# Chunk 1 of the long convolution: forward unit and products ahead of the routing choice, inverse ahead of the routing spread, spectrum unfolded on VectorE

**Profile.** One profiled execution on the slowest core, in us unless ns is written; L12 is line 12 of the kernel. 1 busy time (PEld: TensorE's weight loads), 2 busy tenths in 40 slices (PEclk: granted clock), 3 DMA queues, 4 the chain that ended last, 5 costly groups with the idle time before them and its releaser, 6 DMA issues.

```text
span 422.0 us, 4423 instructions
## 1 busy us (share of the span) xinstructions
PE 392.8 (93%) x1507; PEld 218.5 (52%) x1507; DVE 329.2 (78%) x673; ACT 195.4 (46%) x321; POOL 35.0 (8%) x50
## 2 busy tenths in 40 slices
PE   7785988899999999999999998999999999999993
PEld 3342656687966485354555543344644434444372
DVE  4899999998964995989988898698645872374586
ACT  3354669563156413636165464263058436334432
POOL 2123324211000000000000000000000000000002
PEclk9999899999999999999999999999999999999997
DMA  7400000040000000000000000000000000000001
GB/s 241 165 1 2 0 1 0 2 162 2 0 2 0 2 0 0 2 0 1 2 1 0 2 0 25 0 1 2 0 0 2 26 1 0 2 0 0 2 0 50
DMA packets 5031, 7.31 MB, mean 17 GB/s; under 512 B 913, under 2 KB 3858, under 8 KB 4882
## 3 DMA queue, kind: packets, MB, share of 16 engines
q1 hardware_dynamic: 4176, 5.13, 3.6%
q10 hardware_dynamic: 834, 1.91, 1.3%
HBM read 5.99 MB, written 1.05 MB: 17 GB/s over the span
## 4 chain that ended last, share of the span: by engine, by line
PE 67%; DVE 24%; ACT 3%; issue 2%; DMA 1%; POOL 1%; SPq 0%; POOLq 0%; DVEq 0%; ACTq 0%
PE ring L1386 23%; PE ring L1366 7%; PE ring L1381 4%; PE bankA L198 4%; DVE e2v L968 3%; PE ring L1368 3%; PE bankA L300 2%; PE timebank L300 2%; PE bankA L274 2%; PE specbank L274 2%; PE ring L1411 2%; PE ring L1404 2%; PE ring L1412 1%; PE ring L1406 1%; PE ring L1415 1%
## 5 line engine op out<-in xcount | busy, mean ns | idle before, releaser
L1386 PE MATMUL ring<-hm,wc 128*128 128x512 f32 (+1 forms) x252 | 108.6, 580 | 0.0
L1386 PEld LDWEIGHTS ring<-hm,wc 128*128 128x128 f32 x252 | 46.1, 190 | 61.0 <-issue 54.1
L1599 DVE SCALAR_TENSOR_TENSOR hm<-xtm,cst,h 128x512 f32<-128x512 bf16 x48 | 33.2, 747 | 2.1 <-ACT h L1503 2.1
L1515 ACT ACTIVATE gts<-ring 128x512 f32<-128x512 f32 (+1 forms) x18 | 9.9, 550 | 48.0 <-PE ring L1386 48.0
L1503 ACT ACTIVATE h<-ring,vec 128x512 f32<-128x512 f32 x32 | 21.7, 686 | 18.3 <-PE ring L1368 16.2
L198 PE MATMUL bankA<-wconv,h2w 128*128 128x256 f32 x128 | 30.0, 380 | 0.0
L198 PEld LDWEIGHTS bankA<-wconv,h2w 128*128 128x128 f32 x128 | 24.0, 191 | 3.3
L1366 PE MATMUL ring<-zs,wc 128*128 128x512 f32 x40 | 20.6, 597 | 2.0 <-DVE zs L1689 2.0
L1512 ACT ACTIVATE sps<-ring 128x512 f32<-128x512 f32 x16 | 9.6, 597 | 25.9 <-PE ring L1386 25.9
L1381 PE MATMUL ring<-hm,wc 64*128 64x512 f32 (+1 forms) x84 | 20.7, 571 | 0.4 <-DVE hm L1599 0.4
L1687 DVE SCALAR_TENSOR_TENSOR f2e<-hl,f2e 128x512 f32<-128x512 f32 (+1 forms) x9 | 5.7, 631 | 19.2 <-ACT hl L1549 19.1
(11 more groups left out here) (284 smaller groups left out, 818.6 us busy)
## 6 DMA issues: line engine op xcount, KB each, us to landing
wc<-in_w_c SPq DMA_DIRECT2D x1, 1664.0 KB, 7.2
out<-xall SPq DMA_DIRECT2D x8, 128.0 KB, 1.9
cst<-in_const ACTq DMA_DIRECT2D x1, 838.5 KB, 8.1
wc<-in_x_feat SPq DMA_DIRECT2D x1, 768.0 KB, 9.1
wc<-in_k_time ACTq DMA_DIRECT2D x1, 512.0 KB
bconv<-in_bcast SPq DMA_DIRECT2D x1, 512.0 KB, 9.7
wc<-in_x_feat ACTq DMA_DIRECT2D x1, 256.0 KB, 4.0
wa<-in_w_a SPq DMA_DIRECT2D x1, 256.0 KB, 4.0
```

The lines of the kernel that those rows point to most:

```text
L1386: ins = pe.matmul(dst[:, at], wc[:, w:w + P], hm[:, seat(j, made + g - 1), at], start=False, stop=(g == PAIRS - 1))
L1515: act.activation(dst[:, slot, at], src[:, at], ACT.Tanh, scale=0.5).then_inc(S["kept"], 1)
L1599: dve.scalar_tensor_tensor(hm[:, seat(j, k), :], picked, cst[:, C_EG + g:C_EG + g + 1], h[:, g, :], ALU.is_equal, ALU.mult).then_inc(S["hm ...
```

**Starting point.**

- time, median of 3: 423.88 us (423.80 to 424.86)
- the profiled execution: 423.85 us, span 422.0 us
- PE (TensorE matmul) busy: 392.8 us, 93%
- DVE (VectorE) busy: 329.2 us, 78%
- ACT (ScalarE) busy: 195.4 us, 46%
- chain that ended last: PE 67%, DVE 24%, ACT 3%, issue 2%
- PE busy, 120 to 130 / 130 to 140 / 140 to 150 / 150 to 160 us: 9.87 / 9.42 / 10.00 / 10.00
- DVE busy in the same stretches: 4.86 / 7.27 / 9.72 / 9.46
- PE in the chain at 120.55 us: transposes of chunk 0 / last projections of chunk 3: 0.63 / 1.72 us
- PE in the chain: forward(2, 0) / each of the six matmuls from f1a to halt: 1.73 / 0.86 us
- granted TensorE clock, 90 to 170 us: 1.00 of full speed

**Computes.**

```python
x = _silu(xc)
x_f = jnp.fft.rfft(x, n=n)
k_f = jnp.fft.rfft(k_ssm, n=n)
y = jnp.fft.irfft(x_f * k_f[None], n=n)[..., :Lq]
y = y * _silu(z)                       # D_skip is added first
return jnp.einsum('bhl,dh->bld', y, W_out)
...
logits = _gelu(xf @ w_r1 + b_r1) @ w_r2 + b_r2
top_p, top_i = jax.lax.top_k(jax.nn.softmax(logits, axis=-1), K)   # K = 2 of 8 experts
for _ in range(2):
    hidden = _gelu(jnp.einsum('tc,tch->th', ctx_e, w1) + b1)       # the two chosen experts
    ctrl = jnp.einsum('th,tho->to', hidden, w2) + b2
    ...                                                            # and a shared expert
    halt = jax.nn.sigmoid(_gelu(x_next @ w_h1 + b_h1) @ w_h2 + b_h2)
    refined = _gelu(x_next @ w_f1 + b_f1) @ w_f2 + b_f2
    integrated = integrated + halt * refined * integration_weight
```

**Modification.** Chunk 1 joins `UNFOLDED`. TensorE runs `forward(1, 1)` ahead of the routing network of chunk 0, and both inverses of chunk 1 after its logits and ahead of the spread; `forward(2, 0)` goes ahead of `f1a`. VectorE makes the products of (1, 1) ahead of the choice of experts (`pick`), gates chunk 1 right behind it, and makes the part for the next chunk (`products_late`) after the masks. The wait for the inverse of the chunk before now stands ahead of the sums.

```diff
-FOLDED, UNFOLDED = (2, 3), (2, 3)
+FOLDED, UNFOLDED = (2, 3), (1, 2, 3)
...
                 return
+            if c > 0 and c - 1 not in UNFOLDED:
+                dve.wait_ge(inv_done, CC * c)
             whole = now
             if c > 0:
                 whole = tt
...
                 turn(0)
                 last_pieces()
+                forward(1, 1)
                 route_hidden(0)
                 hiddens(0)
                 logits(0)
-                forward(1, 1)
+                inverse(1, 0)
+                inverse(1, 1)
                 spread(0)
                 beta(0)
                 pair(0, GATE)
-                inverse(1, 0)
-                inverse(1, 1)
+                forward(2, 0)
                 tail(0, "f1a")
                 tail(0, "f1b")
-                forward(2, 0)
                 tail(0, "h1")
                 tail(0, "f2")
                 tail(0, "halt")
...
+                products_now(dve, 1, 1, Xb)
                 pick(0)
+                gate(dve, 1, 0, Yb[0])
+                gate(dve, 1, 1, Yb[1])
                 choices(0)
                 masks_early(0)
                 masks_late(0)
-                products_now(dve, 1, 1, Xb)
+                products_late(dve, 1, 1, Xb)
                 post_beta(0)
                 post_gate(0)
                 post_last(0)
-                products_late(dve, 1, 1, Xb)
-                gate(dve, 1, 0, Yb[0])
-                gate(dve, 1, 1, Yb[1])
                 spectra(dve, 2, 0, Xb)
                 refine(0)
                 residual(dve, 1, Yb[0])
```

**Forecast.** TensorE was taken to set the pace from 120 to 163 us; waits of 1.33 + 1.8 + 1.2 = 4.3 us against 3.57 us saved made it about 0.8 us later: 424.7 us, range 423.1 to 426.0.

**After the run.** New time over old: 1.0077, so slower.

| | before | changed |
|---|---|---|
| time, median | 423.90 us (423.80 to 424.86) | 427.35 us (426.75 to 427.70) |
| ratio | | 1.0077, 95% interval 1.0060 to 1.0093 |
| profiled execution | 423.85 us | 427.46 us |

The change makes the kernel 3.45 us slower, 0.8%. The time lies outside the predicted range.

What follows compares the result with a forecast made beforehand.

Steps and rivals of the forecast that it cites:

- TensorE sets the pace there: From 120 to 163 us, chunk 0's transposes to the end of halt: the chain lies nearly all on TensorE.
- nothing behind the stretch gives or takes: Behind halt: the delay of about 0.8 us is not taken back, as TensorE is nearly without gaps there.
- The later start of the transposes: Chunk 0's transposes: two added VectorE operations ahead of its residual and norm start them 1.33 us later, at 121.9.
- The wait ahead of the inverse: After TensorE's logits, done at 133.7: it waits 1.8 us for VectorE's products, which end at 135.5.
- the halved inverse ends at 139.1: Chunk 1's inverse, halved from 7.14 us to save 3.57 us, ends at 139.1; the spread comes 6.7 us later.
- The wait for xn: Ahead of f1a: TensorE, done with the forward unit at 157.4, waits 1.2 us for xn, ready at 158.6.
- The six matmul passes from f1a to the end of halt: After xn is ready: six TensorE passes of 0.86 us each end halt at 163.8.

**Why the kernel got slower, and where the prediction was wrong.**

The change takes 3.57 us of matmuls from TensorE and makes TensorE wait 1.34 + 2.03 + 1.43 = 4.80 us more for VectorE; on top of that the granted clock fell to half in the second of these waits, which cost 1.54 us. "The inverse" is the inverse transform of chunk 1, which the change halves, and xn is the result of VectorE's control arithmetic, which f1a reads. The account, from where chunk 0's transposes started before to the end of halt:

| | us |
|---|---|
| transposes start later (120.55 to 121.89) | +1.34 |
| wait for the products of (1, 1) ahead of the inverse | +2.03 |
| the inverse, from 7.14 us to 3.57 us at full clock | -3.57 |
| first matmul of the inverse behind a wait | +0.24 |
| the inverse at half clock | +1.54 |
| wait for xn ahead of f1a | +1.43 |
| slower first matmuls of f1a and of f2 (1.10 for 0.86 us each) | +0.48 |
| sum; the end of halt moved by 3.55 us | +3.49 |

The main cause is the order, and the second is the clock. The forward and inverse transforms of chunk 1 were TensorE work that covered VectorE's latency at two places: the forward unit covered the choice of experts, and the inverse, behind the GATE pair, covered the control arithmetic up to xn. In the kernel before TensorE was busy for 16.6 + 7.1 = 23.8 us from the start of the spread to f1a, and VectorE had xn after 22.4 us. In the changed kernel TensorE has 16.6 + 1.7 = 18.4 us of work there and VectorE needs 19.7 us. The rows, first of the kernel before (start of the spread and of f1a in the chain of waits, xn in VectorE's timeline) and then of the changed one:

```profile
132.39 0.45 PE ring L1347 x8
...
156.18 0.86 PE ring L1404 x2
...
154.08 0.69 DVE L1681 SCALAR_TENSOR_TENSOR xn<-gts 128x512 f32<-128x512 f32 x1
```

```profile
141.17 0.24 PE ring L1349 x4
...
160.97 1.10 PE ring L1406 x2
...
160.13 0.69 DVE L1683 SCALAR_TENSOR_TENSOR xn<-gts 128x512 f32<-128x512 f32 x1
```

Three kernels split the 3.55 us. What is compared is the time from the start of chunk 0's transposes to the activation behind halt, 42.55 us before; the later start of the transposes, 1.34 us, is added where chunk 1 is unfolded. With the new order alone, chunk 1 folded as before and the clock never falling, it was 45.47 us, a loss of 2.92 us. With the unfolding added and the wait ahead of the inverse filled, so that the clock stayed up, it was 43.22 us, and the loss 0.67 + 1.34 = 2.01 us: in the new order the unfolding gives back 0.9 of its 3.57 us. With the wait left open the clock fell, it was 44.76 us, and the loss 2.21 + 1.34 = 3.55 us. The unfolding is no gain in the old order either: TensorE waited 3.64 us for xn right behind the inverse that had become 3.57 us shorter, and with the later start of the transposes that kernel lost 2.2 us in its trace. So each half of the change loses alone, and how much is put down to the order depends on which half is counted first. A saving on an engine that then only waits is no saving.

Step by step, as the prediction put it:

- That TensorE sets the pace there and that nothing behind the stretch gives or takes was right: the shift of 3.55 us at halt is 3.54 us in the last tail.
- The later start of the transposes, forecast at 1.33 us, was right (1.34 us). When the first batch's sums and differences were moved behind chunk 0's norm, they started at 120.36 us and the kernel took 425.78 us, 1.57 us less than the changed one.
- The wait ahead of the inverse, forecast at 1.8 us, was 2.03 us; the prediction had left out the hand-over of 0.14 us that stands between VectorE's last sum and the first matmul, though the transposes had shown it.
- **The step that failed is "the halved inverse ends at 139.1", which puts it at full speed behind the wait.** The sum took 3.57 us for it and it took 5.35 us, to 141.17 us. The granted clock fell to 0.50, its lower level, at the end of the 2.03 us wait. With two matmuls whose result nothing reads put into that wait, the clock stayed at 1.00 and the same inverse took 3.81 us: 1.54 us is the clock, 0.24 us the first matmul behind a wait. The prediction put the effect of a wait on the work behind it at nothing, without a reason: it added up the waits as if the matmuls behind them cost the same as without them. A second trace of the unaltered changed kernel showed the fall again, with 5.20 us.
- The wait for xn, forecast at 1.2 us, was 1.43 us. The six matmul passes from f1a to the end of halt, forecast at 5.16 us, took 5.65 us: f1a came behind a wait, and f2 now waits for the gelu of f1b, because forward(2, 0) no longer stands between them. In the list of waits of the changed kernel from 160 to 168 us (who waited for whom, us, times, longest) the weight load of f2 sat idle 0.8 us for it, which the kernel before does not show there:

```profile
PE ring L1406 <- DVE xn L1683: 1.4, 1, 1.4
...
PEld ring L1413 <- ACT hf L1544: 0.8, 1, 0.8
```

So the direction was right and the size was not: 0.8 us was forecast and 3.45 us measured. Of the difference the clock is 1.54 us, the slower first matmuls behind waits are 0.72 us, and the two waits that were taken too short are 0.5 us, all with the same sign. The forecast gave "no change" 0.52 and "slower" 0.32; the interval of the measured ratio, 1.0060 to 1.0093, lies clear of 1.

On the clock: the Trainium skill, page "TensorE: Matmul & The Clock Gate", section "What's actually happening", says that a gate sets the array's clock by how busy the engine has been lately, at one of two rates, and that its period does not start with the kernel, so that the moment of a change differs from run to run. The traces agree on both. The clock in the windows was 1.00 or 0.50, with mixed values only in windows that a change fell into, and in the two traces of the same changed kernel the fall came about 1.9 and 1.5 us after the last matmul. And the length of the wait alone does not decide: it fell behind waits of 2.03 us in both traces of the changed kernel, and stayed up in the one trace of each of two variants, behind 2.10 us where the first batch's sums were moved behind the norm and behind 3.64 us where the chunk was unfolded in the old order. By timed runs, filling that 2.10 us wait with such matmuls was worth about 1.7 us, so in most untraced runs of that kernel the clock probably fell; that is inferred from times and was not seen. What decides in a given execution stays open.

**What to carry to other kernels.**

Before moving or halving work on the busiest engine, ask what latency of another engine it covers where it stands: at each new place compare the work left on TensorE with the other engine's chain that must end by then. Cheaper work that exposes a wait gains only the part that the wait does not take back. And price a new wait of about 2 us on TensorE at more than its length: here one brought 0.24 us for the first matmul and, in both traces of the changed kernel, 1.54 and 1.39 us of half clock, while behind a wait of 2.10 us in another kernel's trace the clock stayed up. Two matmuls without use put into the wait kept the clock up in the one trace of each of two kernels. And when runs of one kernel lie in two groups 1 us apart, compare traces that started alike, or group with group, before reading a median of a few runs.

**What the runs showed of the hardware.**

- The clock fell to half in an idle time of only 2.03 us, in both traces of the changed kernel, before the matmuls went on (at about 135.6 us, with the inverse from 135.82 us, and at about 136.4 us, with the inverse from 136.94 us). It did not fall in the one trace with an idle time of 3.64 us, of the chunk unfolded in the old order, nor in the one with 2.10 us, of the first batch's sums moved. The waits of 1.47 and 1.43 us of the changed kernel were followed by clock 1.00.
- The first matmul group behind a wait took 0.24 us longer than in a full stream: the 128x512 pair 1.10 us for 0.86 us, the inverse 3.81 us for 3.57 us.
- At full clock the 32 matmuls of 128x128 of the inverse take 3.57 us in a full stream (in the old order with the chunk unfolded, from 151.20 to 154.77 us), and 10 to 12 start in a microsecond; at half clock 5 to 7 do. The inverse lost 1.54 us between 135.82 us and the clock's return at about 139.0 us, close to half of the 3.2 us.
- One unchanged kernel has run times in two groups about 1 us apart (423.57 to 423.94 and 424.64 to 424.91 us). Of eight traces the four that reached the second layer 0.8 to 1.1 us late had the pairs of 128x256 matmuls between 6 and 10 us start 0.85 us apart, and the other four 0.43 us apart. The clock row reads 1.00 there in both, so why the rate differed is not shown.
